# Feed-forward steps: the order of variance, similarities, maximum and scaled tile

### What does this kernel compute?

```python
def _layer(x, wqkv, qs, ksc, wo, lg, lb, w1, b1, w2, b2):
    h = shift_token(x)
    q, k, v = jnp.split(h @ wqkv, 3, axis=-1)       # to 8 heads of 64
    q = l2norm(q) * qs
    k = l2norm(k) * ksc
    q, k = rotary_xpos(q, k)
    o = local_attention(q, k, v)                    # softmax over own and previous window
    x = x + o @ wo
    h = shift_token(x)
    mu = h.mean(-1, keepdims=True)
    var = h.var(-1, keepdims=True)
    h = (h - mu) / jnp.sqrt(var + 1e-05) * lg + lb
    a, g = jnp.split(h @ w1 + b1, 2, axis=-1)
    h = a * jax.nn.gelu(g, approximate=False)
    return x + h @ w2 + b2
```

### Which lines change?

In the loop of feed-forward steps, three pairs of calls change places, each on one engine. On TensorE the similarity products of tile s-1 come ahead of the variance product of tile s-3. On ScalarE the copy of the values of tile s comes ahead of the root (logarithm and exponential) of tile s-3. On VectorE the maximum over the similarities of tile s-1 comes ahead of the scaled tile of tile s-3. No instruction is added, removed or resized; the calls behind the loop keep their order.

```diff
@@ TensorE
                 if s >= QT:
                     turn_space_free(0)
                     project_v(s, ps_t0)
+                similarity(s - 1, FILL[1] if s == 1 else 0)
                 if s >= 3:
                     after(pe, summed, s - 3)
                     variance(s - 3)
-                similarity(s - 1, FILL[1] if s == 1 else 0)
                 if s >= 2:
                     weigh_values(s - 2)
@@ ScalarE
                 invert_norms(s)
+                if s >= QT:
+                    keep_v(s, ps_t0)
                 if s >= 3:
                     root_mid(s - 3)
-                if s >= QT:
-                    keep_v(s, ps_t0)
@@ VectorE
                 newton(s)
                 unit_qk(s)
+                top_sims(s - 1)
                 if s >= 3:
                     norm_mid(s - 3)
-                top_sims(s - 1)
                 if s >= 2:
                     divide_heads(s - 2)
                 shift_sims(s - 1)
```

### Where does the old version spend its time?

One profiled execution on the slowest core, in us unless ns is written; L12 is line 12 of the kernel. 1 busy time (PEld: TensorE's weight loads), 2 busy tenths in 40 slices (PEclk: granted clock), 3 DMA queues, 4 the chain that ended last, 5 costly groups with the idle time before them and its releaser, 6 DMA issues.

```text
span 275.2 us, 6208 instructions; the slowest of 8 cores (273.4 to 275.2 us)
## 1 busy us (share of the span) xinstructions
PE 250.5 (91%) x2368; PEld 135.2 (49%) x2368; DVE 222.9 (81%) x372; ACT 198.6 (72%) x403; POOL 42.4 (15%) x81
## 2 busy tenths in 40 slices
PE   8899899899999999999897978889999999989975
PEld 3336222222222222233445456677776777767854
DVE  4669999999999999410389789899999999997652
ACT  2463577889999899988463265787797887948983
POOL 3000101011010110650003303303203032030000
PEclk9999999999999999999999799999999999999999
DMA  6465210535243200000015001000101011010000
GB/s 132 126 230 154 81 35 4 153 138 155 54 119 105 75 26 23 1 8 6 2 26 130 0 2 39 2 4 0 24 17 42 2 39 31 11 41 2 2 20 24
DMA packets 12396, 14.37 MB, mean 52 GB/s; under 512 B 2753, under 2 KB 9225, under 8 KB 12361
## 3 DMA queue, kind: packets, MB, share of 16 engines
q1 hardware_dynamic: 11935, 13.71, 18.2%
q10 hardware_dynamic: 432, 0.27, 0.5%
HBM read 8.11 MB, written 2.85 MB: 40 GB/s over the span
## 4 chain that ended last, share of the span: by engine, by line
DVE 40%; PE 38%; ACT 13%; issue 5%; DMA 3%; POOL 0%; SPq 0%; ACTq 0%; DVEq 0%; POOLq 0%
DVE half_max L1524 27%; PE big L732 5%; PE big L931 3%; PE big L719 3%; DMA x_tok<-in_x 3%; PE big L879 3%; PE big L977 2%; PE big L908 2%; PE big L958 2%; PE big L1009 2%; DVE top L1654 2%; PE big L944 2%; PE big L1026 2%; PE big L924 2%; ACT probs L1249 1%
## 5 line engine op out<-in xcount | busy, mean ns | idle before, releaser
L1524 DVE TENSOR_REDUCE half_max<-big 128x2 f32<-128x1024 f32 x80 | 91.9, 1219 | 2.7 <-PE big L676 2.6
L1249 ACT ACTIVATE probs<-big 128x512 f32<-128x512 f32 (+1 forms) x160 | 80.0, 557 | 11.8 <-PE big L719 10.3
L719 PE MATMUL big<-q_stack,k_stack 51*128 51x512 bf16 (+1 forms) x256 | 47.1, 287 | 2.1 <-DMA q_stack<-max_rows 1.2
L732 PE MATMUL big<-probs,v_slots 128*16 128x290 f32 x512 | 43.3, 412 | 0.3 <-ACT probs L1249 0.2
L676 PE MATMUL big<-k_stack,q_stack 48*128 48x512 bf16 x160 | 40.2, 383 | 3.0 <-DVE half_max L1524 3.0
L413 POOL TENSOR_TENSOR turn_sin<-unit,table 128x512 f32<-128x512 f32 x19 | 24.6, 1317 | 100.6 <-DVE unit L1625 100.6
L719 PEld LDWEIGHTS big<-q_stack,k_stack 51*128 51x128 bf16 x256 | 14.4, 94 | 34.9 <-ACT probs L1249 30.6
L879 PE MATMUL big<-wqkv,x_in 128*128 128x512 f32 x40 | 19.2, 603 | 1.8 <-DVE unit L1625 1.4
L732 PEld LDWEIGHTS big<-probs,v_slots 128*16 128x16 f32 x512 | 8.6, 94 | 23.7 <-issue 19.7
L685 PE MATMUL big<-identity_bf 128*128 128x512 bf16 x52 | 15.6, 396 | 1.0 <-DVE sim_probs L1660 0.7
L676 PEld LDWEIGHTS big<-k_stack,q_stack 48*128 48x128 bf16 x160 | 9.1, 93 | 10.7 <-DVE half_max L1524 6.8
(11 more groups left out here) (184 smaller groups left out, 457.7 us busy)
## 6 DMA issues: line engine op xcount, KB each, us to landing
v_mix<-v_aug SPq DMA_DIRECT2D x20, 130.0 KB, 2.3
wqkv<-in_L_ffn_wqkv SPq DMA_DIRECT2D x2, 768.0 KB
k_stack<-k_rows SPq DMA_DIRECT2D x12, 96.0 KB
k_rows<-parts SPq DMA_DIRECT2D x2, 384.0 KB, 3.4
q_stack<-q_rows SPq DMA_DIRECT2D x12, 60.0 KB
w<-in_L_ffn_w SPq DMA_DIRECT2D x1, 682.0 KB
rope<-in_rope SPq DMA_DIRECT2D x1, 640.0 KB
x_tok<-in_x SPq DMA_DIRECT2D x2, 256.0 KB, 5.4
```

The source lines that it names most:

```text
L719: mm = nc.tensor.matmul(ps_score[at % BANKS][:, cols], k_stack[rows, p, kt * P:(kt + 1) * P], q_stack[rows, p, own], start=True, stop=True)
L732: mm = nc.tensor.matmul(ps_out[at:at + VW, 0:HALF], v_slots[:, kt, 2 * p + a, :], probs[:, (UNITS * p + u) % RING, k, a, b * HALF:(b + 1) ...
L1249: nc.scalar.activation(dst, src, ACT.Exp, scale=ATT_SCALE).then_inc(bank_read, 1)
L1524: nc.vector.tensor_reduce(half_max[:, p % 2, half, :, q], ring[t % 2][:, :, :], AX.X, ALU.max).then_inc(ring_read, 1)
```

### How long did it take before?

| | us |
|---|---|
| time, median of 3 | 277.09 (276.59 to 278.18) |
| the profiled execution's own time | 277.01 |
| its span, slowest core | 275.2 |
| spans of all cores | 273.4 to 275.2 |

### What happened to the run time?

The edit cost 0.71% of the run time.

| | before | changed |
|---|---|---|
| time, median of 11 runs each | 277.21 us (276.59 to 278.23) | 279.24 us (278.70 to 280.04) |
| the profiled execution's own time | 277.01 us | 280.04 us |
| its span, slowest core | 275.2 us | 278.3 us |

The ratio is 1.0071, 95% interval [1.0056, 1.0087]: the change makes the kernel 2.0 us slower.

The account below looks back on a forecast made before the run. It took the gate product, bound by TensorE's order, to wait instead for VectorE's later scaled tile in the feed-forward loop. 0.2 us in each of about six coupled steps makes 1.2 us more: 278.3 us, range 276.4 to 279.7.

Parts of the forecast that it names:

- VectorE's scaled tile falls behind the maximum, 0.2 us late for the gate product: Step shown: scaled tile ends at 199.1 us behind the maximum, so the gate product, possible at 198.92, waits 0.2 us more.
- the step that was forecast: The feed-forward step read from the earlier profile, with its gate product at 198.92 us and scaled tile ended at 197.88.
- Six steps of 0.2 us, 1.2 us in all: Feed-forward loop: 0.2 us more in each of about six coupled steps sums to 1.2 us more.
- 1.0 us to spare in one step: VectorE, step shown: the scaled tile was ready 1.0 us before its gate product, which was bound by TensorE's order.
- The similarities start 0.44 us earlier and gain nothing, as the maximum needs VectorE, which is in its unit tile: TensorE's similarities start 0.44 us earlier, at 195.84; VectorE's unit tile lasts until about 197.5, so the maximum starts at 197.54.
- The root is done before the scaled tile's new turn: ScalarE: with the variance ending at 197.75 us, its root is done before VectorE's later scaled tile; no cost claimed.
- The values' copy is free: ScalarE: the values' copy, no longer behind the root, frees the values' space in time; no cost counted.
- The other side: Loop closes through similarities and softmax: 0.27 us saved in six steps, about 1.6 us, 275.5 us; faster by over 0.5%: 0.13.

### Why was the prediction right, and where it was too small?

The prediction was a slowdown of 1.2 us, from 277.1 to 278.3 us (range 276.4 to 279.7), with 0.42 for slower by over 0.5% and 0.45 for within 0.5%. The change measured 1.0071 [1.0056, 1.0087], 2.0 us slower, 279.24 us. The time is in the range and on the forecast side; the more likely of the two bands was not the one that came.

**Main cause.** The scaled tile comes later in each step, and the gate product waits for it, in a loop that has next to no slack. In the changed kernel TensorE stands still 0.18 to 0.75 us ahead of the gate product in each of the first six steps that have one; before, it never did. From the gate product to the next down product it takes 6.90 us in both, and the down product releases the sum, the unit tile and the next scaled tile on VectorE, so each lateness stays: 0.74 us at the first gate product, 0.25, 0.22, 0.27 and 0.30 us more at the next four, 0.04 and 0.30 at the last two, of which 1.93 us in all are left at the end. The scaled tile moved one more place back, behind the division of the heads, with no work added, made the wait 1.30 us instead of 0.26, the step 1.04 us longer, and the kernel 7.0 us slower than the changed one.

**"VectorE's scaled tile falls behind the maximum, 0.2 us late for the gate product": right.** The gate product waited 0.26 us in the step that was forecast, and the step grew from 11.60 to 11.82 us. The trace bears out the step's form too, a gate product that was bound by TensorE's order and is now bound by VectorE's. By the Trainium skill, page "PSUM — Partial Sum Buffer", section "Engine vs sequencer instructions", matrix products start and complete in program order. The trace agrees: the projections of the next tile (L879), which need no scaled tile, stay behind the waiting gate product for those 0.26 us.

**"Six steps of 0.2 us, 1.2 us in all": mis-sized.** The step of the prediction that failed is the count that took all steps as alike (and six of them, where seven have a scaled tile). The prediction read 1.0 us to spare in one step and let it stand for all. The maximum puts the scaled tile some 1.13 us further behind its unit tile in each step, and the gate product starts 0.06 us behind the scaled tile's end; what is left of that is set by how far ahead of the gate product the scaled tile had been. In the step that was read it was 0.97 us ahead, which makes 0.22 us, as measured. In step 3, the first, it was only 0.45 us ahead (175.24 and 175.69 us), which makes the 0.74 us measured there; in that step TensorE has neither a down product nor a values' projection to do, so it is early for the gate product. With the change in that step alone the kernel took 277.18 us, 0.5 us over before [0.1, 1.0]; with the change in all other steps, 278.39 us, 1.5 us over [1.0, 2.0]. The later steps were 0.2 to 0.3 us each, not 0.2, but for one: the gate product of tile 5 came only 0.04 us later still. VectorE did not wait for the down product ahead of it, neither before nor after the change, so its unit tile was 1.60 us late where the gate product ahead had been 1.78, and 0.22 on top of that is the 1.82 us measured.

**"The similarities start 0.44 us earlier and gain nothing, as the maximum needs VectorE, which is in its unit tile": right.** The maximum started directly behind the unit tile (199.72 us, the unit tile from 198.58 to 199.80). In the step without a values' projection the 0.9 us wait ahead of the variance went away, and the gate product behind it still waited 0.75 us for the scaled tile.

**"The root is done before the scaled tile's new turn": right, but it hid a second cost.** The root was done at 200.66, the new turn came at 200.85. The prediction read this as harmless. With VectorE's pair put back and the other two kept, the kernel took 280.37 us, 3.5 us over before, and VectorE waited 0.71 us in such a step for that root. The scaled tile then started 1.93 us behind the start of its unit tile, where it was 1.14 before and 2.27 with the change. The gate product started 0.05 us behind its end (198.37 and 198.42) and was late by just 0.06 us, 4.76 us behind the down product instead of 4.70. The larger part of the price was VectorE's wait, which left it no other idle time and made the next centre and down products late: 7.16 us from the gate to the down product instead of 6.90. The two make up the step's 11.92 us instead of 11.60. My own expectation for that run, that most of the time would come back, was wrong. Not all of its 3.5 us is this order: the granted clock of TensorE fell behind the loop on five of its eight cores. From the projection ahead of the first swapped pair to the last sum, the three cores whose clock stayed took 109.25 to 109.29 us, against 106.75 before and 108.7 in the changed kernel, and the five others 1.1 to 1.2 us more. So the order alone costs 2.5 us. With VectorE's pair alone, the variance early as before, the kernel took 280.16 us, 3.3 us over; there the maximum waited 0.2 us for the similarities and the scaled tile started 2.56 us behind its unit tile. So neither swap is the culprit by itself: each delays the scaled tile, and the two delays overlap when both are made (2.0 us), since the maximum runs while the root is being made.

**"The values' copy is free": right.** Alone it measured 1.0001 [0.9986, 1.0015].

**The other side,** 275.5 us if the loop closes through the similarities and their softmax, did not come: the chain of waits runs through the unit tile, the maximum and the scaled tile into the gate product, and VectorE's wait for the down product rose from 1.2 to 2.4 us.

Open: TensorE's pair was never swapped by itself. The kernel without VectorE's pair has ScalarE's too, and that its cost is the later variance's rests on the values' copy having cost nothing alone.

### What carries over to other kernels?

Ask of a small instruction on a saturated engine who waits for it, not how long it is: a tile of 0.34 us put behind a maximum of 1.2 us cost 0.2 to 0.3 us in most steps and 0.7 us in the first, and one place further back 1.0 us more, while the busy time of each engine stayed the same. Find the loop that closes from step to step and measure its fixed part (here 6.90 us from the gate to the down product in each order that left TensorE free); what is not fixed is the price of a reordering. Reckon the first steps of a pipeline by themselves, as their slack is another one, and test swaps one by one: here VectorE's cost 3.3 us alone, the other two 2.5 us at the full clock, and all three together 2.0 us.

### What did the runs show of the hardware?

The granted clock of TensorE, 1.00 (2.4 GHz) from 165 to 248 us, fell to 0.50 (1.2 GHz) at about 250 us in the kernel with VectorE's pair put back, on core 0. Ahead of the fall TensorE had waited 1.02 us for the heads' division and 0.69 us for the heads' copy behind the loop, where before it waited 0.18 and 0.69 us. The output projection and the turns of the softmax tile behind it were then slow: the eight turns took 1.92 us (250.25) instead of 1.06 us. The clock fell in the same way on cores 2 to 5. Cores 1, 6 and 7 of the same run stayed at 1.00 there, and from the projection of tile 3 to the last sum they took 109.25 to 109.29 us, where the five others took 110.36 to 110.49: the fall cost 1.1 to 1.2 us. By the Trainium skill, page "TensorE: Matmul & The Clock Gate", section "Part 1: The HAM clock gate (the "warmup" mystery)", the clock depends on how busy the array has lately been; the trace agrees in that the fall came behind the two waits. But core 6 of the same run had the same waits, 1.02 and 0.69 us, and kept 1.00, so from these runs the fall can't be told in advance.

The table load in the loop took 1.23 us of the chain (1.28 us in the timeline), with the GELU ending 0.02 us ahead of it and the heads' copy starting 0.07 us behind it. The Trainium skill, page "ScalarE: Activation LUTs", section "What ACT_TABLE_LOAD costs", has about 1283 ns for the load, with which the trace agrees, and a drain of about 1380 ns for each switch, which the trace does not show here; the measurement decides.
